# A cross-attention layer: batches unrolled and the items of the tensor queue put in another order

### Which function is being tuned?

```python
q = heads(layernorm(x) @ Wq + bq) / sqrt(16)
k = heads(ctx @ Wk + bk)
v = heads(ctx @ Wv + bv)
scores = where(mask, -1e18, einsum('bhqd,bhkd->bhqk', q, k))
x = x + merge(einsum('bhqk,bhkd->bhqd', softmax(scores), v)) @ Wo + bo    # cross-attention
x = x + self_attention(layernorm(x))                                       # 64 tokens a batch
r = sigmoid(xr @ W_r.T); k_act = square(relu(xk @ W_k.T))                  # of layernorm(x), shifted and mixed
x = x + r * (k_act @ W_v.T)
```

### What does the change do?

The order of all items is written out as one list for all 8 batches, without the loop. In each turn S and M (the mask of the scores) stand first, and each transposing item is followed by an item of another kind; E (the exponential) stands after P1. The attention (A) and the transpose of the reciprocals (T) are items of the ring, one turn later than before, and the ring has four banks, the attention's bank among them. The last key item (J7) moves to the first turn of the next batch. The mask of the next batch (N) is made in the seventh turn, and the reciprocals (R) after the fourth and eighth pairs' exponentials. The scores' 1608 columns are cut 512, 512, 512, 72 instead of four times 402. The bias of the values is added to the attention's output instead of to the values. SyncE loads the context after next behind the stacking of the first half of the keys instead of ahead of it.

```diff
     WORK = turns_of(
-        "P0 P1 P2 V0 P3 V1 V2",
-        "P0 P1 P2 P3 V3 V4 C0 C1",
-        "P0 P1 P2 P3 V5 V6 C2 C3",
-        "P0 P1 P2 P3 C4 C5 C6",
-        "P0 P1 P2 P3 K0 K1 K2",
-        "P0 P1 P2 P3 K3 K4 K5",
-        "P0 P1 P2 P3 K6",
-        "P0 P1 P2 P3 K7",
+        "J7 T S A M P0 V0 P1 E V1 P2 V2 P3",
+        "S M P0 V3 P1 V4 E P2 C0 P3",
+        "S M P0 V5 P1 V6 E P2 C1 P3",
+        "S M R P0 C2 P1 C3 E P2 C4 P3",
+        "T S A M P0 C5 P1 C6 E P2 K0 P3",
+        "S M P0 K1 P1 K2 E P2 K3 P3",
+        "S M N P0 K4 P1 E P2 K5 P3",
+        "S M R P0 P1 K6 E P2 P3",
     )
     WORK_LAST = turns_of(
-        "P0 P1 P2 P3 V0 V1 V2",
-        "P0 P1 P2 P3 V3 V4",
-        "V5 P0 P1 P2 P3 V6 W0",
-        "P0 P1 P2 P3 W1 Y0 Y1 Y2 W2 W3 W4",
-        "P0 P1 P2 P3 W5",
-        "P0 P1 P2 P3 W6 X0 X1",
-        "P0 P1 P2 P3 X2 QK0 QK1",
-        "P0 P1 P2 P3 QK2",
+        "J7 T S A M P0 V0 P1 E V1 P2 V2 P3",
+        "S M P0 V3 P1 V4 E P2 P3",
+        "S M P0 V5 P1 V6 E P2 P3",
+        "S M R P0 Y0 P1 E P2 Y1 P3",
+        "T S A M P0 Y2 P1 E P2 P3",
+        "S M P0 W0 P1 W1 E P2 W2 P3 W3",
+        "S M P0 W4 P1 X0 E P2 X1 P3 W5 R",
+        "P0 P1 P2 W6 P3 X2 T QK0 QK1 A QK2",
     )
...
+    def plan():
+
+        halves = {"A": 0, "R": 0, "T": 0}
+        for b in range(B):
+            for g in range(G):
+                for kind, n in (WORK if b < LAST else WORK_LAST)[g]:
+                    if (b, g) == (0, 0) and kind in "ATJ":
+                        continue
+                    if kind in halves:
+                        n = halves[kind]
+                        halves[kind] += 1
+                    yield b, g, kind, n
+
+    PLAN = list(plan())
...
     FIRST = [("C", n) for n in range(NC)] + [("K", n) for n in range(NK)]
-    FUSE = {item: n for n, item in enumerate(FIRST)}
-    BASE = len(FIRST)
+    ORDER = [(kind, 0, n) for kind, n in FIRST] + [use_key(*item) for item in PLAN if item[2] not in "SMENR"]
+    USE = {item: u for u, item in enumerate(ORDER)}
+    HI_COUNT = {item: n + 1 for n, item in enumerate(i for i in ORDER if i[0] in "CK")}
 
...
-        score_banks = stack.enter_context(nc.psum_tensor("score_banks", [P, NCH, 512], F32))
-        ring_banks = [stack.enter_context(nc.psum_tensor(f"ring{n}", [P, 512], F32)) for n in range(3)]
-        pv_bank = stack.enter_context(nc.psum_tensor("pv_bank", [P, 512], F32))
+        score_banks = stack.enter_context(nc.psum_tensor("score_banks", [P, 4, 512], F32))
+        scores_flat = score_banks[:, :, :].rearrange("p n c -> p (n c)")
+        SCORE_CHUNKS = [(at, min(512, KS - at)) for at in range(0, KS, 512)]
+        assert len(SCORE_CHUNKS) == 4
+        RING = 4
+        ring_banks = [stack.enter_context(nc.psum_tensor(f"ring{n}", [P, 512], F32)) for n in range(RING)]
...
+            for b in range(LAST):
+                sp.wait_ge(mask_ready, b + 1)
+                load_mask(b + 1)
+                sp.wait_ge(scores_ready, b * G + G // 2)
+                load_q(b + 1, 0)
+                ring.wait_taken(sp, [USE["K", b + 1, n] for n in range(NCH)])
                 stack_keys(0)
...
+                if b + 2 < B:
+                    for n in range(NC):
+                        ring.wait_filled(sp, USE["C", b + 1, n])
+                    load_context(sp, b + 2)
+                sp.wait_ge(scores_ready, b * G + G)
+                load_q(b + 1, 1)
+                ring.wait_taken(sp, [USE["K", b + 1, NCH + n] for n in range(NCH)])
                 stack_keys(1)
...
 
...
@@ scalar engine @@
+            for b, g, kind, n in PLAN:
+                if kind == "E":
+                    exps(b * G + g + 1)
+                    continue
+                if kind in "SMNRAVY" or kind == "QK":
+                    continue
+                u = USE[use_key(b, g, kind, n)]
+                if kind == "P":
+                    if b == 0 and g == Q_LO_TILE and n == 0:
 
                         act.wait_ge(q_lo_stored, 32)
...
+                    ring.wait_filled(act, u)
+                    bank, tiles = ring.bank(u), PT_TILES[n]
+                    if g % 4 == 0 and n == 0 and b * G + g > 0:
+
+                        ring.wait_filled(act, USE["A", (b * G + g) // 4 - 1])
+                    copy(probsT[:, g % 4, tiles[0]:tiles[-1] + 1, :],
+                         bank[:, 0:len(tiles) * P].rearrange("p (t c) -> p t c", c=P)).then_inc(ring.freed[u % ring.n], 1)
+                elif kind == "T":
+                    ring.wait_filled(act, u)
+                    copy(recipT[:, :], ring.bank(u)[:, 0:P]).then_inc(ring.freed[u % ring.n], 1)
...
@@ vector engine, make_mask @@
+                if b:
+                    dve.wait_ge(masked_ready, b * G)
...
+            for b, g, kind, n in PLAN:
+                if kind == "M":
+                    mask_scores(b * G + g + 1)
+                elif kind == "N":
+                    make_mask(b + 1)
+                elif kind == "R":
+                    dve.wait_ge(probs_ready, 4 * n + 4)
+                    at = n % DH * 4
+                    nc.vector.reciprocal(precip[:, :], psums[:, at:at + 4]).then_inc(recip_step, 1)
+                    dve.wait_ge(recip_step, n + 1)
+                    nc.vector.tensor_tensor(
+                        pair_recip[:, :, :], precip[:, :].unsqueeze(2).broadcast_to([P, 4, PAIR]),
+                        pair_mask.unsqueeze(1).broadcast_to([P, 4, PAIR]), ALU.mult).then_inc(pair_recip_ready, 1)
+                elif kind == "A":
+                    of, half = divmod(n, DH)
+                    u = USE["A", n]
+                    ring.wait_filled(dve, u)
+                    ring.wait_taken(dve, [USE["T", n]])
+                    nc.vector.tensor_tensor(prod[:, :, :].rearrange("p h q -> p (h q)"), ring.bank(u)[:, 0:P], recipT[:, :],
+                                            ALU.mult).then_inc(ring.freed[u % ring.n], 1)
+                    ring.wait_taken(dve, [u])
+
+                    nc.vector.scalar_tensor_tensor(
+                        out=attnT[:, half, of * LQ:(of + 1) * LQ], in0=prod[:, 0, :], scalar=cols[:, 2, half:half + 1],
+                        in1=prod[:, 1, :], op0=ALU.add, op1=ALU.add).then_inc(attended_ready, 1)
...
+                    if kind == "V":
+                        tiles = min(2, KT - 2 * n)
+                        nc.vector.tensor_copy(values[:, 2 * n:2 * n + tiles, :],
+                                              ring.bank(u)[:, 0:tiles * D].rearrange("p (t d) -> p t d", d=D))\
+                            .then_inc(ring.freed[u % ring.n], 1)
...
@@ tensor engine @@
+                for at, width in SCORE_CHUNKS:
+                    last = nc.tensor.matmul(scores_flat[:, at:at + width], q_stack[:, g, :],
+                                            k_stack[:, g, at:at + width], start=True, stop=True)
                 last.then_inc(scores_ready, 1)
...
+            for b, g, kind, n in PLAN:
+                if kind == "S":
+                    scores(b * G + g + 1)
+                    continue
+                if kind in "MENR":
+                    continue
+                if kind == "A":
+                    of, half = divmod(n, DH)
+                    u = USE["A", n]
+                    ring.wait_free(pe, u)
+                    if half == 0:
+                        ring.wait_taken(pe, [USE["V", of, m] for m in range(NV)])
+                    ring.wait_taken(pe, [USE["P", of, half * 4 + p, f] for p in range(4) for f in range(len(PT_TILES))])
+                    for t in range(KT):
+                        for p in range(4):
+                            ch = (half * 4 + p) * PAIR
+                            last = nc.tensor.matmul(ring.bank(u)[p * PAIR:(p + 1) * PAIR, 0:P], values[:, t, ch:ch + PAIR],
+                                                    probsT[:, p, t, :], start=(t == 0), stop=(t == KT - 1))
+                    last.then_inc(ring.filled[u % ring.n], 1)
+                    continue
+                u = USE[use_key(b, g, kind, n)]
+                if kind == "P":
+                    if n == 0:
+                        pe.wait_ge(probs_ready, b * G + g + 1)
+                    ring.wait_free(pe, u)
+                    transposes(ring.bank(u), [probs[:, g % 2, t * P:(t + 1) * P] for t in PT_TILES[n]])\
+                        .then_inc(ring.filled[u % ring.n], 1)
+                elif kind == "T":
+                    pe.wait_ge(pair_recip_ready, n + 1)
+                    ring.wait_free(pe, u)
+                    transposes(ring.bank(u), [pair_recip[:, :, :].rearrange("p a b -> p (a b)")])\
+                        .then_inc(ring.filled[u % ring.n], 1)
+                elif kind == "V":
+                    project_values(n, u)
+                elif kind == "C":
+                    context_transposes(n, u, (b + 1) * 32)
+                elif kind in "JK":
+                    if kind == "K" and n == 0:
```

(124 more changed lines are left out.)

290 lines of the change are left out of this document (86 added, 204 removed).

### Where does the old version spend its time?

The page is one execution under the profiler, slowest core; times in us unless marked ns, Lnnn a source line. Parts: engine busy times, 40 slices in busy tenths (PEclk is TensorE's granted clock), DMA queues, the critical chain, the costliest instruction groups (busy, mean ns, idle before and its releaser), DMA issues.

```text
span 524.3 us, 11758 instructions
## 1 busy us (share of the span) xinstructions
PE 462.0 (88%) x4468; PEld 414.6 (79%) x4468; DVE 303.0 (58%) x568; ACT 330.9 (63%) x606; POOL 29.1 (6%) x40
## 2 busy tenths in 40 slices
PE   3677699899989989998999899989999958888966
PEld 2467599799889979997999799979988957755744
DVE  5255356467556655766575556656755527366574
ACT  2454378568956885787578757866896454704632
POOL 6013000000000000000000000000000001043000
PEclk9796899899989999998999899999998979998979
DMA  8259952893298339636943793399029820000001
GB/s 225 83 114 257 258 150 90 191 201 111 72 196 188 125 71 196 156 125 132 197 94 125 164 198 74 111 196 199 28 47 204 192 91 2 1 2 1 1 1 41
DMA packets 36066, 64.34 MB, mean 123 GB/s; under 512 B 5064, under 2 KB 29264, under 8 KB 36048
## 3 DMA queue, kind: packets, MB, share of 16 engines
q1 hardware_dynamic: 35040, 61.46, 49.3%
q0 software_dynamic: 1008, 2.63, 1.9%
HBM read 21.88 MB, written 2.62 MB: 47 GB/s over the span
## 4 chain that ended last, share of the span: by engine, by line
PE 62%; DMA 11%; SPq 10%; DVE 8%; issue 4%; ACT 4%; ACTq 0%; DVEq 0%
PE ring L967 18%; PE ring L955 15%; PE pv_bank L1117 8%; PE score_banks L1028 8%; SPq L369 7%; DMA k_stack<-keysT 5%; DMA context<-in_ctx_dram 5%; PE ring L984 4%; PE ring L960 3%; DVE probs L783 3%; PE score_banks L960 2%; ACT probs L568 2%; DMA keysT<-in_L_ffn_W_v_dram 1%; DVE keysT L773 1%; SPq L360 1%
## 5 line engine op out<-in xcount | busy, mean ns | idle before, releaser
L545 ACT ACTIVATE probsT<-ring 128x512 f32<-128x512 f32 (+2 forms) x259 | 125.5, 518 | 100.7 <-PE ring L955 98.4
L783 DVE CUSTOM_DVE_ANT_0 probs<-score_banks,mask_add 128x1608 f32<-128x1608 f32 x64 | 117.1, 1830 | 21.3 <-PE score_banks L1028 19.7
L955 PE MATMUL ring<-cst,probs 128*128 128x128 f32 x844 | 123.2, 293 | 3.1 <-ACT wT L545 1.0
L955 PEld LDWEIGHTS ring<-cst,probs 128*128 128x128 f32 x844 | 104.6, 150 | 16.7 <-DVE ctxT_lo L766 5.6
L568 ACT ACTIVATE probs<-probs,xmin 128x1608 f32<-128x1608 f32 x64 | 104.9, 1640 | 9.3 <-DVE xmin L783 8.0
L1028 PE MATMUL score_banks<-k_stack,q_stack 96*128 96x402 f32 x256 | 64.7, 376 | 21.0 <-DMA k_stack<-keysT 19.5
L773 DVE SCALAR_TENSOR_TENSOR keysT<-ring,cols,keysT 128x402 fp32r<-128x402 f32 x64 | 38.6, 632 | 68.1 <-ACT keysT L561 67.9
L1028 PEld LDWEIGHTS score_banks<-k_stack,q_stack 96*128 96x128 f32 x256 | 46.0, 198 | 27.3 <-issue 21.0
L967 PE MATMUL ring<-wv_hi,ctxT_hi 128*128 128x256 f32 x208 | 62.1, 299 | 0.0
L829 DVE TENSOR_TENSOR values<-ring,bv_row 128x512 f32<-128x512 f32 (+1 forms) x56 | 36.6, 654 | 43.0 <-PE ring L967 42.9
L967 PE MATMUL ring<-wv_hi,ctxT_lo 128*128 128x256 f32 x208 | 59.0, 284 | 0.0
(11 more groups left out here) (176 smaller groups left out, 493.7 us busy)
## 6 DMA issues: line engine op xcount, KB each, us to landing
k_stack<-keysT SPq DMA_DIRECT2D x192, 201.0 KB, 4.1
context<-in_ctx_dram SPq DMA_DIRECT2D x7, 1536.0 KB
q_stack<-q_pairs SPq DMA_DIRECT2D x45, 64.0 KB, 2.2
mask_b<-in_mask_BxSxS_bf_dram SPq DMA_DIRECT2D x16, 100.1 KB, 2.8
context<-in_ctx_dram SPq DMA_DIRECT2D x3, 512.0 KB, 8.7
q_pairs<-context POOLq DMA_DIRECT2D x2, 448.0 KB, 7.4
q_pairs<-probsT POOLq DMA_DIRECT2D x2, 448.0 KB, 8.8
context<-in_ctx_dram SPq DMA_DIRECT2D x8, 65.0 KB
```

Source lines behind the costliest of these rows:

```text
L545: return nc.scalar.activation(dst, src, ACT.Copy)
L783: nc.vector.tensor_tensor_reduce(out=probs[:, g % 2, 0:KS].rearrange("p (n c) -> p n c", n=NCH), in0=score_banks[:, :, 0:CH], in1=mask_add ...
L955: last = nc.tensor.transpose(dst[0:width, n * P:n * P + rows], src, ident[0:rows, 0:rows])
```

### How fast was the old version?

| what | before |
|---|---|
| time, median of 3 | 522.46 us |
| span of the profiled execution | 524.3 us |
| TensorE matmuls busy | 462.0 us (88%) |
| ScalarE busy | 330.9 us (63%) |
| VectorE busy | 303.0 us (58%) |
| DMA, mean | 123 GB/s |

### What was predicted before the run?

TensorE was taken as the bound between start and tail, nearly full. Seven batches 2.3 us shorter (16 us) and the last 2 us, start and tail unchanged: 522.5 - 18 = 504 us, range 490 to 518.

### Did it help?

Slower: a run takes 5.1% more time than it did.

| kernel | median us (lowest to highest) | ratio to the kernel before, 95% interval |
|---|---|---|
| before | 522.71 (520.76 to 523.98) | 1 |
| changed | 551.56 (545.11 to 552.82) | 1.051 (1.042 to 1.059) |

What follows compares the result with a forecast made beforehand.

Steps and rivals of the forecast that it cites:

- The change removes no TensorE work: Batches between start and tail: TensorE's work, 46.1 us of a 50.3 us batch, stays; only the lost 4.2 us can shrink.
- full ring banks and hand-offs: What TensorE loses in a batch besides the k_stack wait and clock fall, among them attention's wait for the last copy.
- The prediction's own sum: TensorE's work in one batch added up to 46.1 us of 50.3 us, so 4.2 us are lost.
- A gain of 2.3 us a batch: Saving forecast for each of seven batches, 16 us, with 2 us more off the last.
- Interleaving gives ScalarE's copies time, a fourth bank absorbs the exponential: In the batches, one of the reasons most hand-offs were expected to go, within 2.3 us off each of seven batches.
- has its inputs copied while other items run: In the batches, the moved attention was to find its inputs copied, within 2.3 us off each of seven batches.
- made a turn earlier: In the batches, the mask's earlier making was to help remove hand-offs, within 2.3 us off each of seven batches.
- The k_stack wait: Next batch's scores wait 1.80 us for k_stack; to stay in part, with 5.0 us of items between instead of 5.9.
- the clock's fall after it: After the k_stack wait, 14 transposes take 2.99 us where 13 had taken 1.42: lower clock for some 1.5 us.
- The branch in which ScalarE does not keep pace in the light turns: Batches: if ScalarE lags there, each ends near 49 us and little is won, about 515 us in all.
- The strongest way to slower: k_stack wait 1 us a batch longer, clock low; later K7 delays tail's weights, VectorE waits: 528 us; slower 0.07.

### Why was the prediction wrong?

The main cause: the new order of the items takes away the cover that the old one gave, and TensorE waits for banks. With the old item lists alone put back into the changed code, the kernel took 515.8 us instead of 551.6. TensorE's 33.6 us of waits for VectorE's remainders (the subtraction that ends each context and key item and frees its bank) were gone, and its idle time fell from 90.1 to 67.8 us, as longer waits for DMA took back a part. Unrolling, the fourth bank, the cut scores, the later bias and SyncE's new order together made nothing slower: with them and the old order the kernel was faster than before, by 2.6% (95% interval 1.9 to 3.3) or, by the medians of all executions, 1.4%.

The mechanism, as the timelines show it: in the old order the four P items (transposes of the probabilities) of a turn mostly come in a row. TensorE transposes them in 1.6 us, ScalarE copies them in 1.9 us, just while VectorE masks the next scores (1.8 us), and then the exponential (1.6 us) runs while TensorE projects. In the new order the copies are spread over the turn, and none of the three places tried for the exponential was a good one. Behind the fourth P item it comes at the turn's end and the next turn waits for it (581.5 us, 71.4 us of waits). In the middle it stands ahead of the copies of keys and context, whose banks then need VectorE too, behind its masking and small work, while the P items in between wait in the same strict ring (551.6 us). With one item put behind the last exponential to cover it the kernel took 564.2 us. That the alternation alone, with the exponential last and the attention early, costs this much was not measured; with the attention late in both, the old lists took 543.0 us and the changed kernel 551.6. Along this path 27 of the 36 us come with the late attention (and its small transpose) and 9 with the alternation and the early exponential; along the other, the alternation comes first, costs 48 and the late attention gives 12 back. So no part has a price of its own, and only the order as a whole is shown as the cause. All measured orders with alternation took 544 to 581 us.

Point by point:

- "The change removes no TensorE work", and a batch has little to lose: right. TensorE is busy 47.9 us in a batch after and 48.4 before.
- The rest of the lost time "is full ring banks and hand-offs", most of which were "to go": there was hardly any. The prediction's own sum leaves 0.9 us of it a batch (4.2 less the 1.8 for k_stack and the 1.5 of the clock). In the batch shown of the kernel before TensorE's idle time was 1.9 us, 1.8 of it for k_stack, and no wait of the attention for the last copy is listed. A gain of 2.3 us a batch could hardly come from there.
- "Interleaving gives ScalarE's copies time, a fourth bank absorbs the exponential": this step failed. It counted busy time per engine and not what stands ahead of what in each queue. A batch lost 4.2 us by the prediction's count, and the change was to win back 2.3; measured, a batch became 4.4 us longer, and TensorE's waits in it went from 1.8 to 6.5 us. The fourth bank didn't absorb it, since a ring in strict order passes the slowest bank on to every item.
- The moved attention "has its inputs copied while other items run": wrong twice. It waits up to 0.5 us for the last copy, 5.9 us in all, where the kernel before had none of these waits. And in VectorE's queue its product stood ahead of the masking of scores ready since 344.2 us, which started at 348.3. Swapping these two operations of VectorE alone brought 551.6 to 543.6 us, in part at a higher granted clock (0.958 instead of 0.945). The Trainium skill, page "TensorE: Matmul & The Clock Gate", architectural detail of Part 1, says that ScalarE's and VectorE's queues are strict first-in, first-out; this trace agrees: with the scores ready, VectorE stood idle for 3.01 us until the product could run.
- The mask "made a turn earlier": it left the head of the eighth turn, but stood ahead of a key remainder in the seventh, where a P item waited 1.34 us. Put last, together with the reciprocals, it ended that wait, and the late reciprocals cost more (561.2 us).
- The k_stack wait was to stay in part, and the clock's fall after it: right. In one batch of each it went from 1.80 to 0.8 us (19.5 to 14.1 us in all), and between 365.3 and 370.2 us the granted clock was 0.65, so most of that stretch at 1.2 GHz.
- The branch in which ScalarE does not keep pace in the light turns, "each batch ends near 49 us": the wrong engine, and much too small, as a batch took 54.4 us. In the fourth turn, with three context items, and in the light seventh TensorE waited 1.24 and 1.34 us for banks that ScalarE had copied out in time (by 340.0 and 361.3 us) and VectorE, behind its masking, had not.
- The strongest way to slower named a longer k_stack wait and a late tail, 528 us. Slower had a chance of 0.07. Neither came: the k_stack wait shrank, and from the eleventh attention to the end both kernels take 150 us. The forecast saw the side but not the cause.

### What carries over to other kernels?

When items of several kinds share one ring of banks in strict order, write down for each item what stands ahead of the operation that frees its bank, in each engine's queue; the busy sums say nothing of that. A row of items that one engine empties quickly can be worth more than an even mix, if the row ends just when a long operation of that engine becomes possible. The Trainium skill, page "Perfetto Trace Analysis", section "Optimizing Tensor Performance", advises to rotate independent matmul groups through PSUM banks so that emptying one overlaps filling the next. All kernels here do so, and took from 516 to 596 us: the order in which the banks are emptied decides what that is worth.

Parts of an order do not add: the late attention cost 27 us in the old lists and, together with one key item, saved 12 in the alternating ones. Which bank an item gets in the ring is part of its place: moving one small transpose from ahead of three context items to behind them made the attention wait for a context item's bank, 13.7 us in all. So put back the whole order first, and only then its parts.

### What was not expected of the hardware?

ScalarE's list alone, with the same work on all engines, was worth 80 us (515.8 to 595.9): one long operation placed two short ones too early in an in-order queue. Some 50 us of that were idle time of TensorE, some 31 the same matmuls taking longer, at a mean clock of 0.913 instead of 0.944. And a short wait of TensorE can be followed by several us at the lower clock: after waits of 1.34 and 0.82 us that ended at 363.95 and 365.33, the granted clock was 0.65 until 370.2 us, and six transposes took 1.42 us. Earlier in the same batch (321.8 to 365.3) it was 1.00 in spite of waits of 1.24 and 1.67 us. With the attention late in the old lists, the attention's group took 3.05 us at 1.00 after a wait of 1.96 us (233.62) and 5.8 us at 0.50 after one of 1.97 us (338.83). The total of idle time doesn't decide it either: the changed kernel with the exponential behind P3 had the most of all, 127.2 us, and the highest mean clock, 0.968. What decides it is not shown here.
